# The spread of router scores in the tail of a routed feed-forward layer: 13 of 32 units by DMA, 19 by TensorE

### What does this kernel compute?

```python
router_scores = softmax(xt @ Wr + br)             # token x 64 experts
fs = _grouped_routing_scores(router_scores)       # most entries set to 0, rest divided by their sum
up = einsum('td,edh->teh', xt, Wup) + bup
gate = einsum('td,edh->teh', xt, Wgate) + bgate
h = silu(up) * gate * fs[:, :, None]              # one score for all 32 hidden units of an expert
out = einsum('teh,ehd->td', h, Wdown) + fs @ bdown
x = x + tanh(g_ffn[1]) * out
```

### Which lines change?

Thirteen units (6, 8, ..., 30 in the order of the tail) no longer get a spread matmul. For each of them four DMAs (parts 0 and 1 issued by the sync queue, parts 2 and 3 by ScalarE's) read one row of `fs` (1 partition, 2 KB) and write it to 32 partitions of a buffer in SBUF. There are seven such buffers, four in `silu` and three in `gsb`, both free by then. VectorE waits for the buffer's four DMAs and reads it in place of the PSUM bank. TensorE spreads the other nineteen units, again four of its own ahead. `LATE` is written in another way and is the same list, as NC is 16.

```diff
+        wide_scores = [silu[:, i, :] for i in range(4)] + [gsb[:, i, :] for i in range(3)]
...
+        BY_DMA = [u for u in range(6, 2 * NC) if u % 2 == 0]
+        BY_PE = [u for u in range(len(TAIL)) if u not in BY_DMA]
...
+        def wide_rows(eng, parts):
+
+            for d, u in enumerate(BY_DMA):
+                c, b = TAIL[u]
+                if d == 0:
+                    eng.wait_ge(fs_whole, 1)
+                    eng.wait_ge(hg_done, len(UNITS))
+                    eng.wait_ge(counted, 2 * GH)
+                if d >= len(wide_scores):
+                    eng.wait_ge(h_done, BY_DMA[d - len(wide_scores)] + 1)
+                for j in parts:
+                    row = b * E1 + c * EC + j
+                    eng.dma_start(wide_scores[d % 7][j * EH:(j + 1) * EH, :],
+                                  fs[row:row + 1, :].unsqueeze(1).to_broadcast([1, EH, HALF])).then_inc(spread_in[d % 7], 16)
...
+            wide_rows(sp, (0, 1))       # sync queue, before the stores of the result
...
+            wide_rows(act, (2, 3))      # ScalarE's queue, after its last activation
...
-            def spread(u):
-                c, b = TAIL[u]
-                at_least(pe, h_done, u - 3)
-                if c == 0:
+            def spread(k):
+                c, b = TAIL[BY_PE[k]]
+                if k >= 4:
+                    pe.wait_ge(h_done, BY_PE[k - 4] + 1)
+                if BY_PE[k] % NC < 4:
                     pe.wait_ge(fs_done, 2 * (b + 1))
-                mm(BC[u % 4][:, :], sel[:, c, :], fsr[:, b, :]).then_inc(bc_ps, 1)
+                mm(BC[k % 4][:, :], sel[:, c, :], fsr[:, b, :]).then_inc(bc_ps, 1)
...
             for u, (c, b) in enumerate(TAIL):
-                if u + 4 < len(TAIL):
-                    spread(u + 4)
+                if u in BY_PE and BY_PE.index(u) + 4 < len(BY_PE):
+                    spread(BY_PE.index(u) + 4)
...
-                dve.wait_ge(bc_ps, u + 1)
                 part = hidden_values(c, b)
-                v.tensor_tensor(part, BC[u % 4][:, :], part, ALU.mult).then_inc(h_done, 1)
+                if u in BY_DMA:
+                    d = BY_DMA.index(u)
+                    dve.wait_ge(spread_in[d % 7], 16 * EC * (d // 7 + 1))
+                    spread_scores = wide_scores[d % 7]
+                else:
+                    dve.wait_ge(bc_ps, BY_PE.index(u) + 1)
+                    spread_scores = BC[BY_PE.index(u) % 4][:, :]
+                v.tensor_tensor(part, spread_scores, part, ALU.mult).then_inc(h_done, 1)
```

More of the change, by code:

```diff
@@ L317, in gated_layers @@
         bc_ps = sem("bc_ps")
+        spread_in = [sem(f"spread_in{i}") for i in range(7)]
         h_done = sem("h_done")
@@ L394, in gated_layers @@
         TAIL = [(c, b) for b in range(2) for c in range(NC)]
-        LATE = [(c, 1) for c in range(NC // 2, NC)]
+        LATE = [(c, 1) for c in range(NC - 8, NC)]
+        BY_DMA = [u for u in range(6, 2 * NC) if u % 2 == 0]
+        BY_PE = [u for u in range(len(TAIL)) if u not in BY_DMA]
         UNITS = [(c, b) for c in range(NC) for b in range(2) if (c, b) not in LATE]
@@ L808, in late_unit @@
                 act.wait_ge(late_gate_ps, i + 1)
-                nc.scalar.activation(hidden_values(c, b), pW[:, :], ACT.Identity, bias=bug[:, 1, c:c + 1]).then_inc(late_gate_done, 1)
+                nc.scalar.activation(hidden_values(c, b), pW[:, :], ACT.Identity,
+                                     bias=bug[:, 1, c:c + 1]).then_inc(late_gate_done, 1)
             for u, (c, b) in enumerate(UNITS):
@@ L1115, in _ @@
             pe.wait_ge(allgs_done, 2)
-            def spread(u):
-                c, b = TAIL[u]
-                at_least(pe, h_done, u - 3)
-                if c == 0:
+            def spread(k):
[3 more added lines that the diff above has]
+                if BY_PE[k] % NC < 4:
                     pe.wait_ge(fs_done, 2 * (b + 1))
-                mm(BC[u % 4][:, :], sel[:, c, :], fsr[:, b, :]).then_inc(bc_ps, 1)
-            for u in range(4):
-                spread(u)
+                mm(BC[k % 4][:, :], sel[:, c, :], fsr[:, b, :]).then_inc(bc_ps, 1)
+            for k in range(4):
+                spread(k)
             for u, (c, b) in enumerate(TAIL):
-                if u + 4 < len(TAIL):
-                    spread(u + 4)
+                if u in BY_PE and BY_PE.index(u) + 4 < len(BY_PE):
+                    spread(BY_PE.index(u) + 4)
                 if u == 5:
```

### Where does the old version spend its time?

The page is one execution under the profiler, slowest core; times in us unless marked ns, Lnnn a source line. Parts: engine busy times, 40 slices in busy tenths (PEclk is TensorE's granted clock), DMA queues, the critical chain, the costliest instruction groups (busy, mean ns, idle before and its releaser), DMA issues.

```text
span 281.3 us, 4342 instructions
## 1 busy us (share of the span) xinstructions
PE 242.5 (86%) x1353; PEld 171.4 (61%) x1366; DVE 231.7 (82%) x547; ACT 138.9 (49%) x427; POOL 107.9 (38%) x83
## 2 busy tenths in 40 slices
PE   1889898888989998999997989999997644999994
PEld 0647455566866957688776434444442333999994
DVE  4785799999999999987788499998999948977951
ACT  3667543788887796889556534455544100000000
POOL 3683899899899779311270100000000001000000
PEclk9999999999999999999999799999999855999999
DMA  4379910000000000000000000000000000000101
GB/s 119 81 151 146 199 42 0 2 0 1 2 1 0 2 1 0 2 1 3 0 2 0 0 1 0 2 0 0 0 0 1 1 2 0 0 2 0 39 1 37
DMA packets 12376, 5.94 MB, mean 21 GB/s; under 512 B 3099, under 2 KB 11842, under 8 KB 12354
## 3 DMA queue, kind: packets, MB, share of 16 engines
q1 hardware_dynamic: 11774, 5.66, 10.8%
q10 hardware_dynamic: 580, 0.00, 0.1%
HBM read 5.14 MB, written 0.52 MB: 20 GB/s over the span
## 4 chain that ended last, share of the span: by engine, by line
PE 52%; DVE 18%; POOL 15%; issue 8%; ACT 5%; DMA 1%; SPq 1%; DVEq 0%; POOLq 0%; ACTq 0%
PE pE L1139 10%; POOL products L573 8%; POOL products L563 6%; PE pS L1050 6%; PE pE L1050 6%; PE pO L946 3%; PE pO L1012 2%; DVE sorts L1393 2%; PE pE L934 2%; DVE gsb L1447 2%; DVE sorts L1392 2%; PE pS L1122 2%; PE pS L924 2%; ACT allgs L761 2%; PE pO L1050 2%
## 5 line engine op out<-in xcount | busy, mean ns | idle before, releaser
L563 POOL TENSOR_TENSOR products<-hg_low 128x2048 f32<-128x2048 f32 x8 | 36.1, 4512 | 4.9 <-ACT hg_low L722 4.8
L573 POOL TENSOR_TENSOR products<-eB,hg_low 128x2048 f32<-128x2048 f32 x8 | 36.0, 4508 | 0.0
L608 POOL TENSOR_TENSOR fs<-gt,rT 128x512 f32<-128x512 f32 x1 | 1.3, 1277 | 76.9 <-DVE fsr L1499 76.9
L1050 PE MATMUL pS<-yTD,w_up_gate 128*128 128x512 f32 x48 | 25.5, 614 | 1.3 <-issue 1.1
L1050 PE MATMUL pE<-yTD,w_up_gate 128*128 128x512 f32 x48 | 25.2, 607 | 1.3 <-DVE hg_low L1401 1.2
L814 ACT ACTIVATE silu<-pS,bug 128x512 f32<-128x512 f32 x24 | 16.4, 687 | 19.4 <-PE pS L1050 18.4
L1392 DVE TENSOR_TENSOR sorts<-sorts 128x256 f32<-128x256 f32 x47 | 20.8, 442 | 0.8
L761 ACT ACTIVATE allgs<-h,gex 128x128 f32<-128x128 f32 x64 | 20.2, 394 | 0.1
L1277 DVE TENSOR_REDUCE pE<-products 128x256 f32<-128x2048 f32 x8 | 18.3, 2289 | 1.8 <-POOL products L563 1.7
L1393 DVE TENSOR_TENSOR sorts<-sorts 128x256 f32<-128x256 f32 x47 | 19.7, 420 | 0.0
L1301 DVE TENSOR_REDUCE pE<-products 128x128 f32<-128x2048 f32 x8 | 18.3, 2284 | 0.2 <-POOL products L573 0.2
(11 more groups left out here) (294 smaller groups left out, 626.6 us busy)
## 6 DMA issues: line engine op xcount, KB each, us to landing
x_tok<-in_x SPq DMA_DIRECT2D x2, 256.0 KB, 3.6
we<-in_L_ffn_We SPq DMA_DIRECT2D x1, 512.0 KB
out<-allgs SPq DMA_DIRECT2D x2, 256.0 KB, 2.9
hg_low<-in_L_xattn_Wk SPq DMA_DIRECT2D x2, 64.0 KB, 3.2
hg_low<-in_L_xattn_Wq SPq DMA_DIRECT2D x2, 64.0 KB, 2.8
hg_low<-in_L_xattn_Wv SPq DMA_DIRECT2D x2, 64.0 KB, 2.9
hg_low<-in_L_xattn_Wo SPq DMA_DIRECT2D x2, 64.0 KB, 2.9
fup_in<-in_L_ffn_Wup SPq DMA_DIRECT2D x1, 64.0 KB
```

Of the source, the lines that this page charges most:

```text
L563: nc.gpsimd.tensor_tensor(prod[:, t % 2, :].rearrange("p (h g d) -> p h g d", h=H, g=H), q.unsqueeze(2).to_broadcast([P, H, H, HD]), k.uns ...
L573: nc.gpsimd.tensor_tensor(prov[:, t % 2, :].rearrange("p (h d g) -> p h d g", h=H, d=HD), w.unsqueeze(2).to_broadcast([P, H, HD, H]), v.un ...
L1050: return mm(dst, weights, yTD[:, b * HALF:(b + 1) * HALF])
```

### What were the times without the change?

| | |
|---|---|
| median of 3 runs | 285.8 us (283.67 to 287.17) |
| the profiled execution | 283.27 us, its span 281.3 us |
| mean granted TensorE clock | 0.964 |
| busy: TensorE matmul / weight load | 242.5 us (86%) / 171.4 us (61%) |
| busy: VectorE / ScalarE / GpSimd | 231.7 us (82%) / 138.9 us (49%) / 107.9 us (38%) |
| TensorE busy in 250 to 275 us | 25.00 us of 25.00, in every 5 us stretch 5.00 |
| VectorE busy in the same five stretches | 4.29, 3.40, 4.65, 3.81, 2.08 us |
| one product of VectorE in the tail (L1520, L1528) | 0.68 to 0.69 us |
| one issue of a DMA by the sync queue, early in the kernel | 0.25 to 0.58 us for most |

### Faster or slower?

Change in run time: +19.4%.

| | before | after |
|---|---|---|
| median | 284.9 us (4 runs, 283.67 to 287.17) | 339.38 us (4 runs, 338.17 to 341.33) |
| ratio after / before | | 1.1938, 95% interval 1.1874 to 1.2001 |
| the profiled execution, its span | 283.27 us, 281.3 us | 340.42 us, 338.3 us |
| mean granted TensorE clock | 0.964 | 0.873 |

A forecast was written before the change was run, and what follows sets the result against it. TensorE was taken to bound the tail; 13 spreads of 0.23 us come off, so 285.8 - 3.0 = 282.8 us if the copies land in time. Predicted was 283 us, range 280.5 to 378 us.

The forecast's parts named there:

- two opposite cases: Copies in the tail: landing in time gives 282.8 us; reads of one row queueing gives near 377 us, held nearly as likely.
- the new copies run like the transfers of the kernel before: Tail copies: they run like loads at up to 199 GB/s and a 256 KB store landing after 2.9 us.
- the slow case: Tail copies: reads of one SBUF row queue up behind each other; chance 0.47 of slower by over 2%.
- the fast case: Tail copies land in time and 13 spreads are saved, 282.8 us; chance 0.48 of a time within 2%.
- The strong form: Tail copies: reads of 64 KB at 2.5 us each in a row, 10 us a unit, a time near 377 us.
- a milder one: Tail copies: a milder queue of reads, 4 us a unit, about 300 us.
- The sum of the spreads: TensorE's tail: 13 spreads of 0.23 us taken off its path save 3.0 us.
- VectorE keeps up: Tail: at most three VectorE products of 0.69 us to two units, which TensorE takes in 2.01 us; just keeps up.
- The map of rows to ports: Tail copies: cited skill says DMA bandwidth depends on SBUF ports the partitions reach, about 27 GB/s for partitions 0 to 3.

### Why was the prediction wrong?

The prediction named 283 us as the likeliest case, with no change over 2%; measured were 339.38 us beside 284.9 us, ratio 1.1938. The range of 280.5 to 378 us held the time, but only because it had been stretched over two opposite cases; the case put first was the wrong one.

**The main cause.** The score row of an expert lies in one SBUF row, and the four rows of a unit are neighbours. Reads of these four rows go through one shared path, and both DMA queues wait at it: the DMA engines were busy for seven to eight tenths of the tail and moved 36 to 50 GB/s. In the changed kernel a unit of 256 KB came every 6.38 us (41 GB/s), where TensorE could have taken one every 2.0 to 2.2 us. That pace makes up 48.7 of the 57.0 us by which the span grew, and the late first copied unit 6.7 us. VectorE waited 61.2 us in 13 waits for these copies. With nothing changed but the source, so that each of the 32 destination rows of a copy read a row of its own, the same 52 copies of the same size landed 2.0 us after their issue in place of 10.2 us, and the kernel took 280.4 us beside 283.76 us for the kernel before. With the two queues reading from places 16 or 64 rows apart, a unit came every 3.32 and 3.34 us, and the kernel took 294.05 and 295.7 us; with 32 rows between them, or with all four copies of a unit reading one row, it was 6.39 and 6.33 us a unit and 336.85 and 340.11 us. So the limit belongs neither to a row nor to a distance but to a path that a fixed set of rows shares.

**The step that failed: the new copies run like the transfers of the kernel before.** The prediction took the rate of loads and stores that are spread over all 128 rows of SBUF (up to 199 GB/s; a 256 KB store in 2.9 us) for copies that read one row 32 times. It noted the difference itself, and then gave the slow case slightly less weight than the fast one. No transfer of the kernel before read so few rows of SBUF, so its trace could not carry that choice, and the few source rows were what made the copies slow: 10.2 us from issue to landing, and 2.0 us for the same copies with 32 source rows each.

**The slow case: nearly the right mechanism, wrong price.** The prediction let the reads of one row queue up behind each other. They do queue up, but at a path that the row shares with others: reading one row for all four copies of a unit cost no more (6.33 us a unit) than reading four. The strong form was priced by letting whole 64 KB transfers follow one another at 2.5 us each, 10 us a unit and 377 us; a milder one at 4 us a unit gave 300 us. Measured were 6.38 us a unit, 1.6 us for 64 KB, between the two. The 2.5 us held delay that overlaps when several transfers are on their way: with the sources spread, a copy landed 2.0 us after its issue, and yet 205 GB/s were reached, which is 64 KB every 0.32 us. The first seven units were issued ahead into seven buffers, but buffers only help against delay. Against a rate three times too low they filled late, and VectorE waited for every single unit from the first on.

**The sum of the spreads: right.** 13 spreads of 0.23 us were to give 3.0 us. With the sources changed so that the copies were fast, the stretch from the denominators' matmul to the first addition of the second half's result shrank from 32.05 to 29.06 us, 2.99 us less, and the kernel ran at 0.9903 of the kernel before (interval 0.9861 to 0.9944). In the changed kernel this gain can't be seen, as TensorE waits for VectorE there.

**VectorE keeps up: right, but the sum for it did not show it.** The prediction set three products of 0.69 us, which make 2.07 us, against 2.01 us of TensorE and read this as just keeping up. Added up like this VectorE would fall behind. But its products overlap: with fast copies one started every 0.60 us, three in 1.8 us. VectorE was through at 266.24 us with most of TensorE's last eight down products still to come, so it had room to spare.

**The map of rows to ports: borne out; its rate: not.** The prediction cited the Trainium skill, "SBUF — State Buffer", section "Door 1: The DMA port swizzle": bandwidth depends on the number of ports that the rows reach, with about 27 GB/s for partitions 0 to 3. The runs agree with that section's map: by it a change of 32 in the partition number stays on the port and a change of 64 leaves it, and reading 32 rows apart cost 6.39 us a unit and 64 rows apart only 3.34 us. The figure does not carry over: the reads here moved 41 GB/s from one group of four rows. At 27 GB/s, an estimate from that page's figure, a unit would have taken 9.7 us; the measurement decides.

**TensorE's clock: not foreseen, and of little weight.** With TensorE pausing between units in the changed kernel, the granted clock was 0.50 (1.2 GHz) from 290 to 310 us, and a down product of eight matmuls took 2.08 us in place of 1.05 us. As TensorE was waiting for the copies, only the end pays for it: from the start of the down product of the last copied unit to the start of the first addition it took 5.26 us (329.32 to 334.58 us). With the two queues reading 16 rows apart, at a mean granted clock of 0.97 in the last 12 us, the same work took 2.98 us (285.24 to 288.22 us). So the clock cost about 2.3 of the 57 us.

### What carries over to other kernels?

A copy that spreads few SBUF rows over many is not priced by its bytes, nor by transfers that cover 128 rows: look at which rows it reads, and let copies that run together read from rows 16 or 64 apart, not from neighbours and not 32 apart. Two such places may still be too few: they gave 79 GB/s here, TensorE could have taken 256 KB every 2.0 us, which is 130 GB/s, and the kernel was slower than before (294.05 beside 283.76 us). Before an engine's work is handed to the DMA engines, set the rate at which the consumer takes the pieces against the rate of exactly such a copy; buffers hide a delay but not a rate. And where the trace holds no transfer of the kind that a change adds, its other transfers give no ground for the fast case.

### What did the runs show of the hardware?

- Which rows two concurrent streams of reads touch sets their joint rate: about 41 GB/s for the same row, for neighbours and for 32 rows apart, about 79 GB/s (256 KB in 3.32 and 3.34 us) for 16 and for 64 rows apart, and 205 GB/s over 5 us where each copy reads 32 rows.
- With 1 KB read from each row in place of 2 KB the time fell by more than half: 2.3 to 2.6 us for 128 KB beside 6.0 us for 256 KB, by the queues' issues. No run here shows why.
- A queue behind slow copies also holds its issuing engine: eight issues of 64 KB took the sync queue 22.86 us in the changed kernel and 5.02 us where the source rows were spread.
- VectorE's products of 128 x 512 values last 0.68 to 0.69 us each, but start every 0.60 us when nothing has to be waited for.
